# A doubled embedding table, a shorter index computation and ten warm-up matmuls fewer in a recommender kernel

## The diff under test

The host lays the table down twice, one copy behind the other (26000 rows each). The indices get V = 26000 added: for field 0 by the first VectorE operation, for the other fields through the base of the iota that holds the field offsets. A negative index then lands in the first copy at the row that it would have wrapped to, and the clamp runs from 0 to 2V - 1. Three VectorE operations become two for field 0, and four become two for the other fields. The ten `stay_warm` matmuls between the first-order products (L935) and layer 2 over tile 1 are removed. In `normalise`, called for both tiles of layer 1 and for layer 2, two independent operations change places.

```diff
--- before.py
+++ after.py
@@ -253,8 +253,6 @@
         xi = room(14336, F * NBT).bitcast(i32)
         of = room(14592, F * NBT).bitcast(i32)
         xf = room(14848, F * NBT)
-        neg = room(15104, F * NBT)
-        neg0 = room(15104, NBT).bitcast(i32)
         h1 = room(0, NHT * B).rearrange("p (t b) -> p t b", t=NHT)
         h2 = room(2048, B)
 
@@ -380,7 +378,7 @@
 
         @block.gpsimd
         def _(pool):
-            nc.gpsimd.iota(of, pattern=[[V // F, F], [0, NBT]], base=0, channel_multiplier=0).then_inc(offs_ready, 1)
+            nc.gpsimd.iota(of, pattern=[[V // F, F], [0, NBT]], base=V, channel_multiplier=0).then_inc(offs_ready, 1)
             nc.gpsimd.memset(ident[:], 0.0).then_inc(ident0, 1)
             pool.wait_ge(ident0, 1)
             nc.gpsimd.affine_select(out=ident[:], in_=ident[:], compare_op=ALU.not_equal, fill=1.0, base=0,
@@ -624,9 +622,8 @@
             offsets = idx[:].rearrange("p f t -> p (f t)")
             dve.wait_ge(xs_in, 16)
 
-            link(nc.vector.tensor_scalar(neg0, xi[:, 0:NBT], 0.0, float(V), ALU.is_lt, ALU.mult))
-            link(nc.vector.tensor_tensor(xf[:, 0:NBT], xi[:, 0:NBT], neg0, ALU.add))
-            nc.vector.tensor_scalar(offsets[:, 0:NBT], xf[:, 0:NBT], 0.0, float(V - 1), ALU.max, ALU.min).then_inc(idx_ready, 1)
+            link(nc.vector.tensor_scalar(xf[:, 0:NBT], xi[:, 0:NBT], float(V), 0.0, ALU.add, ALU.max))
+            nc.vector.tensor_scalar_min(offsets[:, 0:NBT], xf[:, 0:NBT], float(2 * V - 1)).then_inc(idx_ready, 1)
 
             for n in range(2):
                 split_rest(n)
@@ -638,9 +635,7 @@
             a, b = NBT, F * NBT
             dve.wait_ge(offs_ready, 1)
             link(nc.vector.tensor_tensor(xf[:, a:b], xi[:, a:b], of[:, a:b], ALU.add))
-            link(nc.vector.tensor_scalar(neg[:, a:b], xf[:, a:b], 0.0, float(V), ALU.is_lt, ALU.mult))
-            link(nc.vector.tensor_tensor(xf[:, a:b], xf[:, a:b], neg[:, a:b], ALU.add))
-            nc.vector.tensor_scalar(offsets[:, a:b], xf[:, a:b], 0.0, float(V - 1), ALU.max, ALU.min).then_inc(idx_ready, 1)
+            nc.vector.tensor_scalar(offsets[:, a:b], xf[:, a:b], 0.0, float(2 * V - 1), ALU.max, ALU.min).then_inc(idx_ready, 1)
             split_low(2)
             take_dense(FIRST_KT, 2 * FIRST_KT, 3)
             take_dense(2 * FIRST_KT, MID_KT, 3)
@@ -740,9 +735,9 @@
                 dve.wait_ge(std_done, t + 1)
 
                 link(nc.vector.reciprocal(bn[:, 2, c], bn[:, 1, c]))
-                nc.vector.tensor_tensor(bn[:, 1, c], bn[:, 2, c], g, ALU.mult)
-                link(nc.vector.scalar_tensor_tensor(out=bn[:, 3, c], in0=bn[:, 4, c], scalar=bn[:, 2, c], in1=bn[:, 2, c],
-                                                    op0=ALU.mult, op1=ALU.mult))
+                nc.vector.scalar_tensor_tensor(out=bn[:, 3, c], in0=bn[:, 4, c], scalar=bn[:, 2, c], in1=bn[:, 2, c],
+                                               op0=ALU.mult, op1=ALU.mult)
+                link(nc.vector.tensor_tensor(bn[:, 1, c], bn[:, 2, c], g, ALU.mult))
                 link(nc.vector.scalar_tensor_tensor(out=bn[:, 5, c], in0=bn[:, 3, c], scalar=1.5, in1=bn[:, 1, c],
                                                     op0=ALU.add, op1=ALU.mult))
                 nc.vector.scalar_tensor_tensor(out=bn[:, 6, c], in0=bn[:, 7, c], scalar=bn[:, 5, c], in1=beta,
@@ -934,7 +929,6 @@
             for t in range(NBT):
                 nc.tensor.matmul(logits[:, t:t + 1], xd[0:SPLIT_K, t * P:(t + 1) * P],
                                  dense[0:SPLIT_K, FM1_COL:FM1_COL + 1], start=(t == 0), stop=False, skip_group_check=True)
-            stay_warm(10, acc[0][1])
             def layer2_act(i):
 
                 pe.wait_ge(h1_done[1], i + 1)
@@ -978,6 +972,7 @@
 
 
     table = np.concatenate([a(L0_rec_emb_tables).transpose(1, 0, 2).reshape(V, ROW), a(L0_rec_fm1_emb)], axis=1)
+    table = np.concatenate([table, table], axis=0)
 
     w1 = np.zeros((NCH * KPC * P, H1), np.float32)
     w1[:K1] = by_field(a(L0_rec_W1).T)
```

## The computation

```python
V = F * V_FIELD                                   # 26 * 1000
X = X_sparse + offsets                            # offsets: field * 1000
fm1 = jnp.sum(fm1_emb[X], axis=1) + bias
fm1 = fm1 + X_dense @ fm1_dense_W.T + fm1_dense_b
E = emb_tables[:, X, :]
A = jnp.transpose(E, (1, 0, 2, 3))
P = A * jnp.swapaxes(A, 1, 2)
fm2 = jnp.einsum('bijd,ij->b', P, mask)[:, None]  # mask: i < j
dnn = A.reshape(A.shape[0], DNN_IN)               # 26 * 26 * 16 = 10816 columns
dnn = dnn + jax.nn.relu(X_dense @ dense_W.T + dense_b)
h = jax.nn.relu(_bn(dnn @ W1.T + b1, g1, beta1))  # 256 columns, statistics over the batch
h = jax.nn.relu(_bn(h @ W2.T + b2, g2, beta2))    # 128 columns
out = h @ Wout.T + bout
return jax.nn.sigmoid(fm1 + fm2 + out)
```

## Baseline

| | |
|---|---|
| time, median of 3 runs | 347.47 us (347.15 to 348.3) |
| time of the profiled execution | 347.17 us |
| span of the profiled execution | 345.4 us |
| TensorE busy | 338.4 us, 98% of the span |
| TensorE's share of the chain that ended last | 95% |
| VectorE, ScalarE, GpSimd busy | 68%, 77%, 62% |
| mean granted TensorE clock | 0.997 |

### Its profile

The page is one execution under the profiler, slowest core; times in us unless marked ns, Lnnn a source line. Parts: engine busy times, 40 slices in busy tenths (PEclk is TensorE's granted clock), DMA queues, the critical chain, the costliest instruction groups (busy, mean ns, idle before and its releaser), DMA issues.

```text
span 345.4 us, 7020 instructions
## 1 busy us (share of the span) xinstructions
PE 338.4 (98%) x2160; PEld 281.1 (81%) x2160; DVE 235.0 (68%) x885; ACT 265.6 (77%) x528; POOL 213.6 (62%) x245
## 2 busy tenths in 40 slices
PE   6999999999999999999999999999999999999996
PEld 4688888888888888888888888888888888888865
DVE  4656566766564566665567776787878798778584
ACT  6687888997879879787878868777777777767754
POOL 6777777777777777777656776377777747000100
PEclk9999999999999999999999999999999999999998
DMA  5776777888877777777746667556678958300000
GB/s 152 198 201 196 229 228 207 234 244 281 255 197 199 222 207 187 203 235 195 202 151 184 200 185 222 144 165 206 197 188 191 241 137 161 80 2 2 0 2 0
DMA packets 22411, 59.84 MB, mean 173 GB/s; under 512 B 4936, under 2 KB 5320, under 8 KB 22376
## 3 DMA queue, kind: packets, MB, share of 16 engines
q0 software_dynamic: 13312, 44.42, 48.2%
q1 hardware_dynamic: 8920, 14.98, 13.6%
q10 hardware_dynamic: 144, 0.01, 0.0%
HBM read 58.69 MB, written 0.70 MB: 172 GB/s over the span
## 4 chain that ended last, share of the span: by engine, by line
PE 95%; DVE 2%; DMA 1%; ACT 1%; issue 0%; SPq 0%
PE acc L863 67%; PE xps L817 13%; PE xps L839 12%; PE acc L880 1%; PE xps L926 1%; DMA kept<-small 1%; PE acc L959 1%; DVE stats L775 1%; PE xps L794 0%; DVE stats L755 0%; PE acc L794 0%; DVE xlo L695 0%; ACT xhi L524 0%; ACT kept L569 0%; DVE kept L607 0%
## 5 line engine op out<-in xcount | busy, mean ns | idle before, releaser
L415 POOL DMA_INDIRECT gath<-table,idx x208 | 203.9, 980 | 65.9 <-issue 56.9
L695 DVE TENSOR_TENSOR xlo<-xps,xhi 128x512 fp32r<-128x512 f32 x167 | 115.4, 691 | 96.5 <-ACT xhi L524 94.6
L863 PE MATMUL acc<-xhi,whi 128*128 128x512 f32 x334 | 145.3, 435 | 0.6 <-DVE xlo L695 0.6
L513 ACT ACTIVATE xps<-xps 128x512 f32<-128x512 f32 x170 | 99.4, 586 | 57.0 <-PE xps L817 55.7
L863 PE MATMUL acc<-xlo,whi 128*128 128x512 f32 x334 | 131.3, 393 | 0.0
L863 PE MATMUL acc<-xhi,wlo 128*128 128x512 f32 x334 | 131.2, 393 | 0.0
L524 ACT CAST xhi<-xps 128x512 fp32r<-128x512 f32 x167 | 99.0, 593 | 10.3 <-PE xps L839 10.0
L839 PEld LDWEIGHTS xps<-identr,gathr 128*128 128x128 f32 x624 | 81.8, 141 | 20.7 <-DMA gath<-table,idx 0.8
L817 PE MATMUL xps<-xd,dense 126*128 126x256 bf16 x340 | 90.5, 287 | 0.0
L839 PE MATMUL xps<-identr,gathr 128*128 128x128 f32 x624 | 83.1, 245 | 0.0
L863 PEld LDWEIGHTS acc<-xhi,wlo 128*128 128x128 f32 x334 | 62.7, 188 | 14.3
(11 more groups left out here) (82 smaller groups left out, 124.0 us busy)
## 6 DMA issues: line engine op xcount, KB each, us to landing
wraw<-w1t SPq DMA_DIRECT2D x43, 256.0 KB, 3.4
gath<-table,idx POOLq DMA_INDIRECT x208, 3.5
dense<-parts SPq DMA_DIRECT2D x24, 84.0 KB
parts<-dense SPq DMA_DIRECT2D x3, 227.7 KB, 3.6
dense<-d SPq DMA_DIRECT2D x1, 227.9 KB, 4.0
dense<-d SPq DMA_DIRECT2D x1, 227.5 KB, 4.1
kept<-small SPq DMA_DIRECT2D x1, 196.0 KB, 2.6
w<-w2t SPq DMA_DIRECT2D x1, 128.0 KB, 3.9
```

The lines of the kernel that those rows point to most:

```text
L415: nc.gpsimd.indirect_dma_start(gath[:, f % NA, t, :], None, table, bass.IndirectOffsetOnAxis(ap=idx[:, f, t:t + 1], axis=0)).then_inc(gath ...
L513: nc.scalar.activation(xps[u % NPS][:], xps[u % NPS][:], ACT.Relu).then_inc(relu_done, 1)
L695: nc.vector.tensor_tensor(x_at(xlo, late_lo, u), xps[u % NPS][:], x_at(xhi, late_hi, u).bitcast(f32), ALU.subtract).then_inc(lo_done, 1)
L863: ins = nc.tensor.matmul(acc[t][g][:], weights, moving, start=(kt == 0 and term == 0), stop=(kt == NKT - 1 and term == 2))
```

## Timing with the edit

The edit hardly moved the run time (-0.21%).

| | before | after |
|---|---|---|
| time, median of 14 runs each | 347.26 us (346.92 to 348.49) | 346.69 us (346.12 to 347.29) |
| ratio | 1 | 0.9979, 95% interval 0.9971 to 0.9986 |
| time of the profiled execution | 347.17 us | 346.73 us |
| its span | 345.4 us | 344.9 us |

The kernel is faster by 0.57 us by the medians and by 0.73 us (0.49 to 1.01) by the ratio. That lies inside the range of the prediction, clear of noise, and at half to two thirds of the forecast sum of 1.15 us.

A forecast was written before the change was run, and what follows sets the result against it. The prediction took TensorE to bound the kernel, at 95% of the chain that ended last. Gains of 0.85 + 0.15 + 0.15 = 1.15 us would take 347.47 to about 346.3 us, range 345.6 to 347.1.

The forecast's parts named there:

- Warm-ups: Ahead of layer 2 over tile 1: without the ten warm-ups its first quarter completes at about 336.33, not 337.18; gain about 0.85 us.
- The last piece of h1: End of layer 2 over tile 1: written at 336.94, needs about 0.7 us of matmuls; fourth quarter's statistics start near 337.67.
- Order in the normalisation: In each of three normalisations the longer operation goes first, the shorter ends behind it; 0.05 us each, 0.15 us in all.
- Start: Field 0's index loses one dependent operation, gathers begin 0.2 us sooner, first transposes wait less; 0.15 us counted.
- the other fields' indices: Index computation at the start: these are not needed for several microseconds, so shortening them gives nothing.
- at most those 0.18 us come back: First transposes waited 0.18 us for gathers and TensorE has work until then, which caps the start's gain.
- The slower rival: TensorE's clock falls in gaps between pieces of h1, later work runs at half speed; about 349 us, chance of slower 0.07.

## Looking back

### Why the prediction had the direction and the range, and missed a part of the sum

I gave 0.56 to a gain of over 0.3%, and it came to 0.21%. Of the three terms of my sum only the first, the warm-ups, is in the result; that 346.69 us still lies in the range of 345.6 to 347.1 is owed to the width of the range and not to the other two. The main cause of the measured outcome is the removal of the ten warm-ups: with them alone gone the kernel took 346.68 us against 347.40 (ratio 0.9984, 0.9974 to 0.9994), while the whole change took 0.9979 of the time before. From the first statistics of layer 1 to the last sigmoid it is 13.83 to 13.85 us in the four profiled kernels that have the ten warm-ups, and 13.24 to 13.26 us in the four that lack them. All that differs in that stretch is the step from the first piece of h1 to the first statistics of layer 2, 1.98 us against 1.38 to 1.39.

- **Warm-ups, forecast 0.85 us, measured 0.60 us.** The mechanism was right: layer 2 then waits for pieces of h1, and the statistics run back to back behind the first quarter. The term was mis-sized at one step. I gave the matmuls 0.30 us from the second piece of h1 to the complete first quarter. After the change ScalarE writes that piece by 336.17, its product runs on TensorE from 336.22 to 336.71, and the statistics start at 336.75: 0.58 us. Each 128-column product is two matmuls, and the second begins 0.21 us behind the first and takes 0.28 us; in the kernel before, behind the warm-ups, four such matmuls in a row took 0.61 us and began 0.11 us apart. The four statistics then take 1.73 us without a gap, so nearly all of the 0.28 us too little went straight to the end. The last piece of h1, by which I had set the fourth quarter, no longer sets it: from the second piece on, TensorE works without a pause to the end of layer 2.
- **Order in the normalisation, forecast 0.15 us, measured nothing.** I expected the shorter operation, put second, to end sooner. Before, in the normalisation of tile 1, the second operation began 0.07 us after the first (334.45, 334.52) and the next one, which needs both, 0.32 us after the first (334.77). After, the second begins 0.14 us after the first (334.59, 334.73) and the next one 0.33 us after the first (334.92). The longer operation, put first, holds the second back by what the order was to win. From the first statistics of layer 1 to the last sigmoid the kernel without warm-ups and with the old order took 13.24 us, those with the new order 13.25 to 13.26.
- **Start, forecast 0.15 us, measured nothing clear.** I expected the gathers to begin 0.2 us sooner and the first transposes of gathered rows, which had waited 0.18 us for them, to follow. With the index change alone the kernel took 347.44 us against 347.40 with the table doubled, and 347.45 against 347.40 with one table. The first gather did begin 0.13 to 0.22 us sooner. The failed step is that this reaches the transposes and that nothing else comes of it. Three things stood behind it.
  - The removed VectorE operations moved the next one, of 0.85 us, onto the start of the fourth gather, which in those two runs took 1.47 and 1.48 us in place of 1.11; the eighth was issued at 13.44 and 13.49 in place of 13.23. I had said that the other fields' indices give nothing, and did not ask what their shorter computation lets VectorE start sooner.
  - TensorE's own preparation, the products and warm-ups ahead of those transposes, ends at about the time at which the gathered rows are there, and that time differs from profile to profile. The wait of 0.18 us stood in one of the two profiles with the old index computation. In the other, with only the ten warm-ups gone, the transposes follow the last weight loads of the preparation without a wait: those end at 11.50 and the transposes begin at 11.51. The preparation begins when the load of the dense inputs lands. The first use of that load came at 3.70 to 3.85 us in four profiles, two with the old index computation and two with the new, and at 4.13 to 4.36 us in the other four, which are those with a short fourth gather. There the eighth gather was issued over 0.5 us sooner than before, and in three of these four layer 1 still began later than before (13.68 to 14.02 us against 13.45). With the operation of 0.85 us moved off the gather the index change took 0.9989 of the time before (0.9977 to 1.0001), and the whole change 0.9980 with that move against 0.9981 without it.
  - I had said that at most those 0.18 us come back. But TensorE of the kernel before waited for gathers again behind the first transposes, 0.24 us at 16.50 and 0.41 us at 22.65 us. The three kernels that began layer 1 later with a short fourth gather had neither wait, and made up about 0.2 us of their delay near 22.7 us: their first statistics of layer 1 came at 329.50 to 329.82 us, against 329.49 before.
- **The slower rival, the clock falling in the gaps between the pieces of h1, did not come.** The matmuls of layer 2 over tile 1 kept their pace: those on 256 columns start 0.21 to 0.22 us apart after the change, as before, and the granted clock from 335.0 to 338.4 us is 1.00 in both profiles (the level of 2.4 GHz).

What stays open is the fourth profile with a short fourth gather, the first one of the whole change. There TensorE's preparation ran faster, the first transposes began at 11.02 us and the lead reached 0.58 us; near 58 us TensorE then waited 0.94 us for a gather whose landing took 5.17 us. No other profile has that wait. Before, the same gather landed in about 3.4 us. Landing times differ from one profile to the next, so this is one way to lose the lead, and how often it occurs was not measured.

### What to carry to other kernels

Filler work that stands on the chain is worth what its follower can do in its place: subtract the follower's own wait, and its first product's full length, not its pace in a stream. When an operation off the critical path is removed, look at what its engine then starts sooner, and what another engine begins at that moment. Where one wait of some 0.2 us separates two paths, making one path shorter by more than that wait wins nothing until the other is shortened too. And a wait of that size, seen in one profile, is worth looking for in a second one before a gain is put on it.

### What the runs showed of the hardware

A VectorE operation with both inputs in SBUF holds up a gather that GpSimd begins meanwhile. A gather that meets no VectorE operation takes 0.94 to 0.97 us; the first one of each run takes 1.18. With the index change alone the operation L605 ran to 8.55 us and the fourth gather, begun at 7.90, ended at 9.37, 0.82 us behind it; before the change the operation L642 ended at 8.35 and the fourth gather at 9.17, again 0.82 us. A held gather thus needs 0.12 us less than its own length once the operation is done, so an operation costs it time only if it is still under way about 0.12 us after the gather's start. The subtraction that makes xlo, with one input in PSUM, was the only operation under way at that moment in over fifty gathers of the trace before and held none of them. The one that makes wlo, with both inputs in SBUF, was so in 10 gathers of that trace and held 7 by over 0.1 us; the other three gathers had begun ahead of it, by 0.03 us. Two inputs are not the only case: a copy of gathered rows, with its one input in SBUF (kept<-gath), was so in 6 gathers and held 4. The Trainium skill, "SBUF — State Buffer", section "Who interferes with whom", says: "A DVE instruction with two SBUF inputs contends with a GpSimd instruction that reads SBUF". These traces agree, with ends 0.82 us behind such an operation, and the indirect gather, which takes its indices from SBUF, behaves as such an instruction. That it is this reading that waits was not tested.

TensorE's preparation ran at two paces. Twelve transposes of the prepared operands took 0.87 us (from 6.33 us) in the first profile after the change and 1.51 us in the others, and in a second profile of the kernel after the four warm-up matmuls at 9.12 us took 1.06 us, the four like them at 11.29 us 0.60, with starts 0.21 and 0.11 us apart. That is near a factor of two from one matmul to the next, as between the two levels of the clock (1.2 and 2.4 GHz), but the view by windows gives a granted clock of 1.00 for these stretches too, so the cause was not shown.
